# Cross-attention with a routed feed-forward: V projected in halves, values in two batches, the output stored from two queues

### What does this kernel compute?

```python
def block(x, ctx, mask):                      # x, ctx: (4, 256, 128) f32
    q, k, v = layernorm(x) @ w_q.T, ctx @ w_k.T, ctx @ w_v.T      # 16 heads of 8
    scores = where(mask == 0, -1e9, q @ k.T / sqrt(8))            # for each head
    x = x + (softmax(scores) @ v) @ w_o.T + b_o
    h = layernorm(x)
    top, weight = gate(h)        # sigmoid, 2 of 4 groups, 8 of 32 experts, scaled by 2.5
    routed = sum(weight * down(silu(h @ gate_e.T) * (h @ up_e.T)))
    return x + routed + shared_mlp(h)
```

### What does the change do?

V's two halves (128 context rows each) go to two PSUM banks, 5 and 6; the second half is projected behind the first 8 score products, and the late scores wait until both are copied. The early values run in two batches, one ahead of and one behind the turn of pair 5; pairs 6 and 7 are turned at once behind that, ahead of the two residual products. ScalarE instead of VectorE copies turned pair 6. The centred x is computed ahead of the variance with epsilon. The output is stored as two halves of 64 rows, one from SyncE's queue and one from ScalarE's.

```diff
+V_BANK = (5, 6)
-ACT_COPIES = (3,)
+ACT_COPIES = (3, 6)
...
             sp.wait_ge(y_ready, 1)
-            sp.dma_start(out, y_sb[:, :]).then_inc(stored, 16)
+            sp.dma_start(out[0:HALF, :], y_sb[0:HALF, :]).then_inc(stored, 16)
...
+            def project_values(c):
+                nc.tensor.matmul(ps[:, V_BANK[c], 0:P], ctxT[:, c * P:(c + 1) * P], wv,
+                                 start=True, stop=True).then_inc(v_ps, 1)
...
+            def early_values(s):
+                for c in range(KC):
+                    for r in range(RG):
+                        head_values(r, s, c)
...
             pe.wait_ge(d_wv, 16)
-            for c in range(KC):
-                last = nc.tensor.matmul(ps[:, 5, c * P:(c + 1) * P], ctxT[:, c * P:(c + 1) * P], wv,
-                                        start=True, stop=True)
-            last.then_inc(v_ps, 1)
+            project_values(0)
...
             pe.wait_ge(rstdT_ready, 1)
-            pe.wait_ge(v_ready, 1)
+            project_values(1)
+            pe.wait_ge(v_ready, KC)
             pe.wait_ge(q_ready, 4)
...
             pe.wait_ge(*copied(3))
-            for s in (0, 1):
-                for c in range(KC):
-                    for r in range(RG):
-                        head_values(r, s, c)
+            early_values(0)
             turn(5)
+            early_values(1)
+            turn(6)
+            turn(LAST)
             pe.wait_ge(*copied(4))
             pe.wait_ge(xb_ready, 1)
             nc.tensor.matmul(ps[:, X_BANK, 0:D], ident[:, :], xb[:, :], start=True, stop=False)
-            turn(6)
             pe.wait_ge(*copied(5))
             pe.wait_ge(centred_ready, 1)
             nc.tensor.matmul(ps[:, C_BANK, 0:P], xb_centred[:, :], ident[:, :], start=True, stop=False)
-            turn(LAST)
             pe.wait_ge(*copied(6))
...
-            act.wait_ge(v_ps, 1)
             act.wait_ge(pool_set, 1)
             for c in range(KC):
-                last = nc.scalar.activation(
+                act.wait_ge(v_ps, c + 1)
+                nc.scalar.activation(
                     v_wide[:, c, :, :].rearrange("k r (s x) -> k r s x", s=SL)[:, :, :, 0:DK],
-                    ps[:, 5, c * P:(c + 1) * P].rearrange("k (r s d) -> k r s d", r=RG, s=SL), ACT.Copy)
-            last.then_inc(v_ready, 1)
+                    ps[:, V_BANK[c], 0:P].rearrange("k (r s d) -> k r s d", r=RG, s=SL), ACT.Copy).then_inc(v_ready, 1)
...
             exponentials(7)
+            turned_copy(6)
...
             gated(3)
+            act.wait_ge(y_ready, 1)
+            act.dma_start(out[HALF:P, :], y_sb[HALF:P, :]).then_inc(stored_by_act, 16)
+            act.wait_ge(stored_by_act, 16)
...
-            nc.vector.tensor_scalar(vareps[:, :], mean_var[:, 1:2], EPS, None, ALU.add).then_inc(vareps_ready, 1)
             nc.vector.tensor_scalar(xc[:, :], x_sb[:, :], mean_var[:, 0:1], None, ALU.subtract).then_inc(xc_ready, 1)
+            nc.vector.tensor_scalar(vareps[:, :], mean_var[:, 1:2], EPS, None, ALU.add).then_inc(vareps_ready, 1)
...
             turned_copy(5)
-            turned_copy(6)
             dve.wait_ge(p_ready, H)
```

More of the change, by code:

```diff
@@ L47 @@
 WARM = 8
+HALF = P // 2
 CTX0, WK0, KPACK = 0, S, S + P
@@ L161, in build @@
         down_done, y_ready, stored = sem("down_done"), sem("y_ready"), sem("stored")
+        stored_by_act = sem("stored_by_act")
         def copied(j):
@@ L481, in _ @@
             link(nc.vector.bn_aggr(mean_var[:, :], stats[:, :]))
+            nc.vector.tensor_scalar(xc[:, :], x_sb[:, :], mean_var[:, 0:1], None, ALU.subtract).then_inc(xc_ready, 1)
             nc.vector.tensor_scalar(vareps[:, :], mean_var[:, 1:2], EPS, None, ALU.add).then_inc(vareps_ready, 1)
-            nc.vector.tensor_scalar(xc[:, :], x_sb[:, :], mean_var[:, 0:1], None, ALU.subtract).then_inc(xc_ready, 1)
             dve.wait_ge(xcT_ps, 1)
```

### What does the profiler show before the change?

The page is one execution under the profiler, slowest core; times in us unless marked ns, Lnnn a source line. Parts: engine busy times, 40 slices in busy tenths (PEclk is TensorE's granted clock), DMA queues, the critical chain, the costliest instruction groups (busy, mean ns, idle before and its releaser), DMA issues.

```text
span 35.2 us, 758 instructions; the slowest of 8 cores (34.4 to 35.2 us)
## 1 busy us (share of the span) xinstructions
PE 29.9 (85%) x268; PEld 22.5 (64%) x268; DVE 22.5 (64%) x74; ACT 15.7 (45%) x48; POOL 7.8 (22%) x29
## 2 busy tenths in 40 slices
PE   0999909989969998999999589999999999999300
PEld 0333006689155443779665369999999999999100
DVE  0000173795999999994991372488898988983300
ACT  0096001340999989999643003890167426000000
POOL 3894024000000597778000006200000000000000
PEclk9999999999999999999999999999999999999999
DMA  0029941234499999998986200000000000000020
GB/s 0 0 82 254 284 68 17 33 59 120 125 297 238 307 317 346 327 356 287 356 356 246 109 20 0 0 0 0 9 0 0 0 19 0 0 0 0 0 63 12
DMA packets 1587, 4.14 MB, mean 118 GB/s; under 512 B 176, under 2 KB 1200, under 8 KB 1200
## 3 DMA queue, kind: packets, MB, share of 16 engines
q1 hardware_dynamic: 1296, 3.77, 35.1%
q10 hardware_dynamic: 288, 0.33, 3.1%
HBM read 4.03 MB, written 0.07 MB: 117 GB/s over the span
## 4 chain that ended last, share of the span: by engine, by line
PE 56%; DVE 21%; DMA 10%; ACT 3%; issue 2%; DVEq 0%
PE ps L352 10%; PE ps L398 10%; PE ps L362 10%; DMA x_sb<-in_x 10%; DVE minus_masked L499 8%; PE ps L258 6%; PE ps L252 5%; DVE probT L513 4%; PE ps L240 4%; DVE minus_top L507 3%; ACT prob L428 3%; PE ps L346 1%; PE ps L330 1%; PE ps L275 1%; PE ps L369 1%
## 5 line engine op out<-in xcount | busy, mean ns | idle before, releaser
L252 PE MATMUL ps<-ident,prob 128*128 128x128 f32 x32 | 5.2, 285 | 0.5 <-ACT prob L424 0.3
L265 PE MATMUL ps<-const-bfloat16-1.0 128*32 128x512 bf16 x11 | 4.7, 561 | 0.8 <-PEq L644 0.8
L252 PEld LDWEIGHTS ps<-ident,prob 128*128 128x128 f32 x32 | 3.4, 140 | 2.5 <-ACT prob L424 1.8
L424 ACT ACTIVATE prob<-minus_masked,minus_top 128x256 f32<-128x256 f32 x8 | 3.9, 494 | 1.4 <-DVE minus_top L499 1.4
L513 DVE COPY probT<-ps 128x512 f32<-128x512 f32 x6 | 4.0, 685 | 0.5 <-PE ps L252 0.5
L352 PE MATMUL ps<-x1cT,wu_sb 128*128 128x128 f32 x32 | 4.1, 278 | 0.0
L362 PE MATMUL ps<-x2T,wg_sb 128*128 128x128 f32 x32 | 4.1, 275 | 0.0
L459 ACT ACTIVATE gate<-ps 128x512 f32<-128x512 f32 x4 | 2.4, 598 | 3.5 <-PE ps L362 3.5
L352 PEld LDWEIGHTS ps<-x1cT,wu_sb 128*128 128x128 f32 x32 | 3.8, 192 | 0.0
L362 PEld LDWEIGHTS ps<-x2T,wg_sb 128*128 128x128 f32 x32 | 3.8, 192 | 0.0
L398 PE MATMUL ps<-wd_sb,hid 128*128 128x128 f32 x32 | 3.8, 276 | 0.0
(11 more groups left out here) (107 smaller groups left out, 40.8 us busy)
## 6 DMA issues: line engine op xcount, KB each, us to landing
wu_sb<-in_wuT SPq DMA_DIRECT2D x1, 1088.0 KB, 12.1
wg_sb<-in_wgT SPq DMA_DIRECT2D x1, 1088.0 KB, 14.6
wd_sb<-in_wdT SPq DMA_DIRECT2D x1, 1088.0 KB, 17.5
k_in<-in_kpack ACTq DMA_DIRECT2D x1, 192.0 KB, 3.6
mask_sb<-in_mask ACTq DMA_DIRECT2D x1, 128.0 KB, 3.8
o_in<-in_opack SPq DMA_DIRECT2D x1, 80.0 KB, 5.3
row_sb<-in_rows SPq DMA_DIRECT2D x1, 80.0 KB, 8.9
q_in<-in_qpack SPq DMA_DIRECT2D x1, 66.0 KB, 3.6
```

Source lines behind the costliest of these rows:

```text
L252: last = nc.tensor.transpose(t_place(j, i)[:, c, :], prob[:, j, i, c * P:(c + 1) * P], ident[:, :])
L265: nc.tensor.matmul(ps[0:ROWS, bank, :], ones[:, 0:ROWS], ones, start=True, stop=True, skip_group_check=True)
L424: nc.scalar.activation(prob[:, j, i, :], minus_masked[:, j, i, :], ACT.Exp, scale=-1.0, bias=minus_top[:, j, i:i + 1], accum_out=z[:, h:h ...
```

### How fast was the old version?

| what | before |
|---|---|
| runs | 37.33 us median of 3 (37.01 to 38.78) |
| profiled execution: its own time | 37.14 us |
| profiled execution: span of the slowest core (core 3) | 35.2 us |
| spans of the 8 cores | 34.4 to 35.2 us |
| TensorE (PE) busy | 29.9 us, 85% |
| VectorE (DVE) busy | 22.5 us, 64% |
| ScalarE (ACT) busy | 15.7 us, 45% |
| chain that ended last | PE 56%, DVE 21%, DMA 10%, ACT 3% |

### Did it help?

New time over old: 1.0255, so slower.

The changed kernel takes 38.19 us (median of 4 runs, 37.93 to 39.22) against 37.17 us before: the ratio is 1.0255, with a 95% interval of 1.0188 to 1.0321. It is slower, by about 0.95 us (0.0255 x 37.17).

The account below looks back on a forecast made before the run. Up to the end of attention, hand-offs between VectorE, ScalarE and TensorE were taken to bound the kernel. The sum was 37.33 + 0.35 (V) + 0.05 (swap) - 0.1 (attention's end) - 0.1 (store) = 37.5 us, range 36.8 to 38.1 us.

Parts of the forecast that it names:

- V in halves: Between early and late scores: late scores wait 0.8 us, partly covered by slack, so VectorE's chain slips about 0.35 us.
- The store: Output at the kernel's end: one 64 KB transfer takes 1.6 us, mostly fixed; two halves gain 0.1 us.
- The end of attention: Last turn drops its 0.70 us wait for pair 5's copy, but residual products precede the values; 0.1 us gained.
- The swap of centring and variance: Ahead of the first scores: computing centred x before the variance adds perhaps 0.05 us.
- The way to be slower that the prediction named: Late scores wait longer, exponentials also await V's second copy, second store queue gains nothing: 38.2 us; chance of slower 0.17.

### Why was the prediction wrong?

The change made the kernel slower by 2.55% (38.19 against 37.17 us as medians of all runs). The main causes are the split store (+0.51 us behind the last addition) and the second half of V between the two halves of the scores (+0.41 us on the way to the late exponentials); the new order at the end of attention adds 0.16 us. The three add up to 1.08 us. The mean span of a core grew from 34.84 to 35.79 us, 0.95 us; the 0.13 us between would lie ahead of the first score, whose start differs by more than that from core to core (6.4 to 7.2 us before), and no run isolated it. The prediction said 37.5 us and no change beyond 2%.

- **V in halves: the mechanism held, and the size came out nearly right by luck.** The prediction had the late scores wait 0.8 us for V's second half, 0.47 us of it covered by slack, and VectorE's chain slip by 0.35 us. Between the end of the early scores and the start of the late ones the chain shows 0.79 us, from 7.97 to 8.76 us: 0.43 us of TensorE, 0.29 us of ScalarE's copy and 0.07 us of hand-offs, where the prediction had 0.3, 0.23 and 0.25 us. It left out that the 32 passes of the scores take longer in two pieces (2.30 us) than in one (2.01 us), so that the late scores ended 1.07 us later. The slack was larger than counted as well: the late exponentials came 0.41 us later. TensorE's 0.32 us of slack before the turn of pair 0 went, and VectorE then waited 0.34 us for that turn. With V's projection alone put back the stage fell from 6.29 to 5.86 us and the kernel to 37.73 us.
- **The store: the step that failed.** The prediction took the store to be "most of it fixed" and let two halves gain 0.1 us; they cost 0.51 us, the largest error of its sum. A store of 64 rows was dearer to issue than one of 128 (0.53 against 0.35 us), with nothing else in flight as well, and stored alone it ended 0.28 us later behind the last addition (2.25 against 1.97 us), though it carries half the bytes; the half on ScalarE's queue landed another 0.2 us later, and the end waits for the later one. Whether that 0.2 us is ScalarE's queue or the second transfer is open. With one store put back the last stage fell from 2.48 to 1.98 us and the kernel to 37.45 us; the split alone, added to the kernel before, took 37.62 us. The Trainium skill, page "DMA: Bandwidth & Descriptors", section "Rules for kernel authors", advises of two transfers to disjoint halves of the partitions "Don't bother", and one of 128 partitions instead, because both halves use the same engines. The trace agrees on the advice (2.48 against 1.98 us); it puts part of the cost elsewhere, since the half alone, sharing with nobody, already takes 2.25 us.
- **The end of attention: wrong sign.** The prediction let the last turn leave its wait for the copy of pair 5, 0.70 us on the chain, and counted 0.1 us gained; it cost 0.16 us. That wait was not idle time: before, TensorE ran one residual product and the turn of pair 6 in it and was idle for 0.05 us. After, the last turn does end earlier, 4.75 instead of 5.04 us after the first late exponential (core 1), but both residual products now follow it. The prediction did say that they stand ahead of the values, but gave them too little: 0.22 us each, 0.44 us of work on the path for 0.29 us gained. With the old order and the old copy put back the stage is 6.51 us again; with the copy alone put back to VectorE it stays at 6.67 us, so it is the order. Which part of the order it is, the place of the products or the early values in two batches, no run parted; the chain points to the products.
- **The swap of centring and variance** was expected to cost 0.05 us; no run isolated it, but the traces show no cost: from the mean and variance to the first score the quickest of the 8 cores takes 2.42 us before and after.
- **The way to be slower that the prediction named**, 38.2 us, had the time but mostly not the reasons: V's second half held the late scores 0.79 us, as estimated, and ScalarE's second copy of V did not hold the exponentials (the first one began 1.77 us after the first score against 1.72 us before, and ScalarE sat idle for 0.48 us ahead of the first late one). It had the second store queue gain nothing, where it lost 0.51 us. The time was made up by the store and the order.

One thing stays open: the kernel's time does not follow the stages everywhere. With the store alone put back, the stages are still 0.58 us longer than before the change, and the slowest span 0.5 us longer (medians 35.7 and 35.2 us), but the kernel's time only 0.49% (0.18 us) longer, because what lies outside the slowest span was 1.74 us there and 1.93 us before. With the split store alone added, the last stage grew by 0.51 us and the kernel's time by 0.28 us, with 1.73 us outside the slowest span. No run tells why.

### What carries over to other kernels?

A short last store should be priced by a row of the same shape, rows and all, and not by its bytes: here half the rows took longer to issue and to land than all of them. Before an operation that must be copied out is moved between two runs of products, add up product, copy and both hand-offs (0.79 us here) and what the broken run itself loses (0.29 us here), and set it against the slack of the engines that wait for what follows. And when a wait on the chain is removed by changing the order, ask what was done in that wait: of the 0.70 us here all but 0.05 us was filled with work of TensorE, and work that ran in it can end up on the path.

### What did the hardware show unexpectedly?

The issue of a store of 64 rows of 512 bytes took 526 ns on SyncE and 548 ns on ScalarE, that of 128 such rows 348 ns on SyncE; it was the same 526 ns with no other transfer in flight. From the end of the issue to the landing it was 1.2 us for the whole store, 1.3 us for a half from SyncE, alone or beside the other, and about 1.5 us for the half from ScalarE. The packets in the same traces (core 1) show where the time went: the first data starts 0.82 us after the end of the last addition with the whole store, 1.14 us with the half alone and 1.31 us with ScalarE's half in the changed kernel, while from the first packet's start to the last one's end it is 0.43, 0.38 and 0.39 us. So the loss lies ahead of the first byte, more than half of a lone half's 0.28 us in its issue (0.18 us).
